# A fused retention and mixture-of-experts layer on eight cores: a new order of the first loads, layer norm inside the steps, group norm in two parts, the output projection ahead of the expert blocks, down weights gathered from fp32, x of the tail loaded elsewhere

## What was changed

SyncE loads only the parts of the constants that are needed first, starts the later x tiles once wv has landed and no longer puts an xT load in front of them. GpSimd loads the first wqk pair before wv and releases the others as the Q projections go on. Only four tiles are normalized before the steps, the other 12 inside steps 0 to 12. The one-hots and tables of the routing move from steps 24 to 27 to the output projection (the first one-hot to steps 29 and 30), and VectorE does their multiplication in GpSimd's place. The group norm is done for six pairs of heads, and then for two. All of the output projection stands ahead of the first block. The bf16 copy of the down weights in DRAM is gone: down weights are gathered from the fp32 tensor and cast by that DMA. Weights of blocks 0 to 3 are issued ahead of the first rows. The tail has six gather buffers instead of four and makes its diagonals there; ScalarE issues the loads of its x, five tiles after block 8 and 11 after blocks 74 and 75.

```diff
@@ -77,7 +78,6 @@
...
     xn_d = nc.dram_tensor("xn", [L, D], BF16, kind="Internal").ap()
-    wdb_d = nc.dram_tensor("wdb", [NE * 128, 4096], BF16, kind="Internal").ap()
     y_d = nc.dram_tensor("y", [NB * 128, D], BF16, kind="Internal").ap()
...
@@ -113,7 +113,7 @@
         SLOT0, SLOT1, SLOT2, SLOT3, SLOT4 = 14336, 20480, 8192, 26624, 32768
-        slot = [SLOT0, SLOT1, SLOT2, SLOT3, SLOT4]
+        slot = [SLOT0, SLOT1, SLOT4, SLOT3, SLOT2]
         wgu = [ab(o, 4096) for o in slot]
...
@@ -160,14 +160,15 @@
...
-        yg = [[ab((SLOT2 if i < 2 else SLOT3) + (i % 2) * 2048 + j * 512, 512) for j in range(4)] for i in range(4)]
+        yg = [[ab((SLOT1 if i < 3 else SLOT4) + (i % 3) * 2048 + j * 512, 512) for j in range(4)] for i in range(NG)]
...
@@ -246,39 +248,31 @@
             def store_xn(t):
                 sync.wait_ge(v_xn, t + 1)
-                sync.dma_start(out=xn_d[t * 128:(t + 1) * 128, :], in_=xn[t % 8]).then_inc(d_xn, 16)
+                sync.dma_start(out=xn_d[t * 128:(t + 1) * 128, :], in_=xn[t % 8]).then_inc(d_xs[t % 8], 16)
             load_x(0)
-            sync.dma_start(out=cst, in_=cst_d).then_inc(d_cst, 16)
+            sync.dma_start(out=cst[:, 0:128], in_=cst_d[:, 0:128]).then_inc(d_id, 16)
             for t in range(1, 4):
                 load_x(t)
+            sync.dma_start(out=cst[:, 128:NCST], in_=cst_d[:, 128:NCST]).then_inc(d_cst, 16)
+            sync.dma_start(out=mq_all[:, 0:512], in_=mq_d[:, 0:512]).then_inc(d_mq, 16)
+            sync.wait_ge(d_wv, 32)
+            for t in range(4, 8):
+                load_x(t)
+            sync.dma_start(out=mq_all[:, 512:2048], in_=mq_d[:, 512:2048]).then_inc(d_mq2, 16)
             sync.dma_start(out=cst2, in_=cst2_d).then_inc(d_cs2, 16)
             sync.dma_start(out=wrt, in_=wrt_d).then_inc(d_cs2, 16)
-            sync.dma_start(out=mq_all, in_=mq_d).then_inc(d_mq, 16)
-            for t in range(4, 8):
-                load_x(t)
-                store_xn(t - 4)
             load_xt(0)
             load_xt(1)
-            for t in range(8, 12):
-                load_x(t)
-                store_xn(t - 4)
-            load_xt(2)
-            load_x(12)
-            store_xn(8)
-            load_xt(3)
-            load_x(13)
-            store_xn(9)
-            load_xt(4)
-            load_x(14)
-            store_xn(10)
-            load_xt(5)
-            load_x(15)
-            store_xn(11)
-            load_xt(6)
-            for t in range(12, 16):
+            for t in range(4):
                 store_xn(t)
-            load_xt(7)
...
+            for t in range(4, 16):
+                store_xn(t)
+                if t + 4 < 16:
+                    load_x(t + 4)
+                if 2 <= t - 5 < NK:
+                    load_xt(t - 5)
...
@@ -286,18 +280,6 @@
...
                 sync.dma_start(out=y_d[b * 128:(b + 1) * 128, :], in_=yb[i % 4]).then_inc(d_ys[i % 4], 16)
-                if i == 74:
-                    sync.wait_ge(t_y, 75)
-                    for t in range(6):
-                        sync.dma_start(out=xf[t], in_=x_d[t * 128:(t + 1) * 128, :]).then_inc(d_xf[0], 16)
-                if i == 75:
-                    sync.wait_ge(t_y, 76)
-                    for t in range(6, 12):
-                        sync.dma_start(out=xf[t], in_=x_d[t * 128:(t + 1) * 128, :]).then_inc(d_xf[1], 16)
-                if i == 76:
-                    sync.wait_ge(t_y, 77)
-                    for t in range(12, 16):
-                        sync.dma_start(out=xf[t], in_=x_d[t * 128:(t + 1) * 128, :]).then_inc(d_xf[2], 16)
             for t in range(NT):
...
@@ -308,22 +290,19 @@
         def _(gpsimd):
...
                 gpsimd.memset(xb[i].bitcast(F32), 0.0).then_inc(p_ini, 1)
...
+            gpsimd.wait_ge(d_x[3], 16)
+            gpsimd.dma_start(out=wqk[0], in_=wqk_d[0:128, :]).then_inc(d_wqk[0], 16)
             for i in range(2):
...
                                  in_=wv_d[:, i * 4096:(i + 1) * 4096]).then_inc(d_wv, 16)
-            for hp in range(NP):
+            for hp in range(1, NP):
+                if hp >= 3:
+                    gpsimd.wait_ge(t_q, hp - 2)
                 gpsimd.dma_start(out=wqk[hp], in_=wqk_d[hp * 128:(hp + 1) * 128, :]).then_inc(d_wqk[hp], 16)
...
             gpsimd.dma_start(out=wout, in_=wout_d).then_inc(d_wo, 16)
-            for e in range(NE):
-                gpsimd.dma_start(out=wdb_d[e * 128:(e + 1) * 128, :],
-                                 in_=wd_d[e * 128:(e + 1) * 128, :]).then_inc(d_cv, 16)
...
-            for j in range(4):
-                gpsimd.wait_ge(v_ob, j + 1)
-                gpsimd.tensor_tensor(oneb, oneb, TKH[:, :, None].broadcast_to([128, 16, 80]),
-                                     op=ALU.mult).then_inc(p_ob, 1)
...
@@ -348,39 +327,40 @@
...
                 gpsimd.indirect_dma_start(
-                    out=wdn[s], out_offset=None, in_=wdb_d,
+                    out=wdn[s], out_offset=None, in_=wd_d,
                     in_offset=bass.IndirectOffsetOnAxis(ap=IDX[:, b:b + 1], axis=0),
...
-            gpsimd.wait_ge(v_tok, 1)
-            gpsimd.wait_ge(d_xn, 16 * NT)
-            gpsimd.wait_ge(p_ini, 4)
-            for i in range(4):
-                rows(i)
             gpsimd.wait_ge(v_idx, 1)
-            gpsimd.wait_ge(d_cv, 16 * NE)
             gpsimd.wait_ge(t_V, 2 * NT)
+            for q in range(8):
+                gpsimd.wait_ge(d_xs[q], 32)
             gate_up(0)
-            down(0)
...
             gate_up(1)
+            down(0)
             down(1)
...
-            gpsimd.wait_ge(t_tab, 4)
-            gpsimd.wait_ge(v_wj, 1)
-            gate_up(2)
-            down(2)
...
             gpsimd.wait_ge(t_o, NI)
-            for i in range(3, NS):
-                gate_up(i)
-                down(i)
+            gate_up(2)
+            down(2)
+            gate_up(3)
+            down(3)
...
+            gpsimd.wait_ge(v_tok, 1)
+            gpsimd.wait_ge(p_ini, 4)
+            for i in range(4):
+                rows(i)
+            gpsimd.wait_ge(v_wj, 1)
+            gpsimd.wait_ge(t_tab, 4)
+            gate_up(4)
+            down(4)
             for i in range(NB):
...
@@ -399,13 +379,13 @@
...
             for t in range(NT):
-                if t >= 4:
-                    gpsimd.wait_ge(t_z, t - 3)
+                if t >= NG:
+                    gpsimd.wait_ge(t_z, t - NG + 1)
                 for j in range(4):
                     gpsimd.indirect_dma_start(
-                        out=yg[t % 4][j], out_offset=None, in_=y_d,
+                        out=yg[t % NG][j], out_offset=None, in_=y_d,
                         in_offset=bass.IndirectOffsetOnAxis(ap=SLI[:, t * 4 + j:t * 4 + j + 1], axis=0)
-                    ).then_inc(d_yg[t % 4], 16)
+                    ).then_inc(d_yg[t % NG], 16)
...
@@ -465,26 +445,10 @@
-            tensor.wait_ge(v_ini, 2)
-            for t in range(5):
-                if t < 4:
-                    xn_turn(t)
-                if t == 1:
-                    tensor.wait_ge(d_wv, 32)
-                if t == 2:
-                    column_sums()
-                if t >= 1:
-                    u = t - 1
-                    for h in range(2):
-                        if u >= 2:
-                            tensor.wait_ge(a_v, 2 * (u - 2) + h + 1)
-                        v_half(u, h, (0, 3)[u % 2] + h)
...
@@ -568,38 +529,43 @@
...
-            xn_turn(4)
+            tensor.wait_ge(v_ini, 2)
+            for t in range(4):
+                xn_turn(t)
             q_project(0)
             k_project(0)
-            for i in range(NI + 1):
+            tensor.wait_ge(d_wv, 32)
+            for t in range(4):
+                for h in range(2):
+                    if t >= 2:
+                        tensor.wait_ge(a_v, 2 * (t - 2) + h + 1)
+                    v_half(t, h, (3, 6)[t % 2] + h)
+            for i in range(NI):
                 g, hp = i // 8, i % 8
...
                     q_project(i + 1)
-                if i < NI:
-                    k_turn(i)
-                    scores(i)
+                k_turn(i)
+                scores(i)
                 if i + 1 < NI:
                     k_project(i + 1)
-                if i < 24 and i % 2 == 0:
+                if i < 24 and i % 2 == 1:
                     tensor.wait_ge(v_q, i + 2)
                     v_half(4 + i // 2, 0, 0)
+                if i == 2:
+                    column_sums()
                 if 4 <= i < 12:
...
                     prefix()
-                if 25 <= i < 29:
-                    table(i - 25)
                 if i >= 1:
                     outs(i - 1)
-                if i < NI:
-                    incs(i)
+                incs(i)
+                if i < 24 and i % 2 == 1:
+                    v_half(4 + i // 2, 1, 6)
                 if i < 24 and i % 2 == 0:
-                    tensor.wait_ge(a_xt, 5 + i // 2)
-                    v_half(4 + i // 2, 1, 6)
```

(270 more changed lines are left out.)

94 lines of the change are left out of this document (37 added, 57 removed).

## The computation

```python
def _layernorm(x, axis=-1, eps=1e-5):
    m = jnp.mean(x, axis=axis, keepdims=True)
    v = jnp.var(x, axis=axis, keepdims=True)
    return (x - m) / jnp.sqrt(v + eps)

def attn(x, Wq, Wk, Wv, gn_weight, gn_bias, Wout):   # 16 heads of 64
    Q = jnp.einsum('bld,hde->bhle', x, Wq)
    K = jnp.einsum('bld,hde->bhle', x, Wk)
    V = jnp.einsum('bld,hde->bhle', x, Wv)
    Dm = _decay_mask(Lq)                             # g_h ** (l - m), l >= m
    scores = jnp.einsum('bhle,bhme->bhlm', Q, K) * Dm[None] / math.sqrt(HEAD_DIM)
    out = jnp.einsum('bhlm,bhme->bhle', scores, V)
...
    mean = jnp.mean(c, axis=(2, 3), keepdims=True)   # per head, over all positions
    var = jnp.var(c, axis=(2, 3), keepdims=True)
    c = (c - mean) / jnp.sqrt(var + EPS)
...
    c = c * gn_weight[None, :, None] + gn_bias[None, :, None]
    return c.transpose(0, 2, 1) @ Wout

def ffn(x, router_weight, router_bias, w_gate, w_up, w_down):   # E = 16, I = 512
    combine = _route(xf, router_weight, router_bias)  # sigmoid, 2 of 4 groups, top 4
    for e in range(E):
        g = xf @ w_gate[e].T
        u = xf @ w_up[e].T
        y_e = jax.nn.silu(g) * u @ w_down[e].T
        out = out + combine[:, e:e + 1] * y_e

xn = _layernorm(x)                                    # x: 8 x 2048 x 1024
return x + attn(xn, ...) * _silu(ffn(xn, ...))
```

## Where the time went without the edit

| | us |
|---|---|
| median of 3 runs | 1165.98 (1104.55 to 1173.47) |
| the profiled execution | 1104.71 |
| its span, core 1, the slowest | 1103.1 (cores 1058.4 to 1103.1) |
| mean granted TensorE clock, of full speed | 0.885 |
| first K projection on the chain of waits | 74.55 |
| first gate projection of the blocks on the chain | 409.22 |
| gate projection after the last tiles of the output projection | 516.10 |
| store of y before the gathers of the tail, in the chain | 985.35, for 12.85 |
| busy: TensorE, VectorE, ScalarE, GpSimd | 854.3, 382.9, 330.1, 341.2 |
| DMA moved | 180.27 MB, mean 163 GB/s |

### Profiler output for the unedited kernel

The page is one execution under the profiler, slowest core; times in us unless marked ns, Lnnn a source line. Parts: engine busy times, 40 slices in busy tenths (PEclk is TensorE's granted clock), DMA queues, the critical chain, the costliest instruction groups (busy, mean ns, idle before and its releaser), DMA issues.

```text
span 1103.1 us, 23290 instructions; the slowest of 8 cores (1058.4 to 1103.1 us)
## 1 busy us (share of the span) xinstructions
PE 854.3 (77%) x8794; PEld 568.9 (52%) x8794; DVE 382.9 (35%) x807; ACT 330.1 (30%) x580; POOL 341.2 (31%) x340
## 2 busy tenths in 40 slices
PE   1669367998856658879999669996999999963555
PEld 0334123444423344446888558886888888841111
DVE  2246223366576643323333112221222222211434
ACT  1225223554432240002333213332333333310111
POOL 2000000300013250102555324553555555306883
PEclk9889778998987769989999879998999999986765
DMA  9980324499999399921658994669493873996885
GB/s 187 222 264 10 125 73 148 87 118 113 116 114 106 69 186 209 193 82 50 119 155 161 225 264 87 197 136 236 109 237 122 190 190 78 227 369 214 276 274 202
DMA packets 58972, 180.27 MB, mean 163 GB/s; under 512 B 24044, under 2 KB 24300, under 8 KB 51952
## 3 DMA queue, kind: packets, MB, share of 16 engines
q0 software_dynamic: 36544, 118.58, 55.6%
q1 hardware_dynamic: 22320, 60.20, 15.4%
HBM read 528.90 MB, written 50.07 MB: 525 GB/s over the span
## 4 chain that ended last, share of the span: by engine, by line
PE 59%; DMA 17%; DVE 9%; issue 5%; POOL 5%; SPq 2%; another core or an unknown queue 1%; ACT 1%; DVEq 0%; POOLq 0%; ACTq 0%
PE parena L620 12%; PE parena L631 11%; PE parena L645 10%; DMA arena<-x 8%; DMA arena<-xn,arena 7%; PE parena L672 5%; PE parena L511 5%; POOL arena L405 4%; PE parena L432 4%; PE parena L500 3%; PE parena L609 3%; DMA arena<-y,arena 2%; DVE arena L730 1%; DVE arena L819 1%; DMA y<-arena 1%
## 5 line engine op out<-in xcount | busy, mean ns | idle before, releaser
L620 PE MATMUL parena<-arena 128*128 128x128 bf16 x2528 | 162.4, 225 | 0.0
L1065 DVE TENSOR_TENSOR arena<-arena,parena 128x512 bf16<-128x512 f32 x79 | 54.3, 687 | 297.6 <-PE parena L631 297.6
L631 PE MATMUL parena<-arena 128*128 128x128 bf16 x2528 | 157.1, 221 | 0.0
L620 PEld LDWEIGHTS parena<-arena 128*128 128x128 bf16 x2528 | 152.8, 101 | 1.2
L645 PE MATMUL parena<-arena 128*128 128x512 bf16 x632 | 149.3, 379 | 1.0 <-DVE arena L1071 1.0
L631 PEld LDWEIGHTS parena<-arena 128*128 128x128 bf16 x2528 | 147.8, 99 | 0.0
L342 POOL DMA_INDIRECT arena<-wgu,arena x79 | 78.1, 988 | 216.9 <-PE parena L631 203.2
L1218 ACT CAST arena<-parena 128x512 bf16<-128x512 f32 x79 | 46.3, 586 | 232.2 <-PE parena L645 232.2
L334 POOL DMA_INDIRECT arena<-xn,arena x79 | 79.3, 1004 | 83.7 <-PE parena L609 44.2
L709 PE MATMUL parena<-arena 128*128 128x512 bf16 x128 | 50.7, 568 | 62.0 <-DMA arena<-y,arena 60.6
L350 POOL DMA_INDIRECT arena<-wdb,arena x79 | 78.2, 990 | 57.6 <-PE parena L609 46.2
(11 more groups left out here) (126 smaller groups left out, 818.4 us busy)
## 6 DMA issues: line engine op xcount, KB each, us to landing
y<-arena SPq DMA_DIRECT2D x79, 256.0 KB
arena<-x SPq DMA_DIRECT2D x32, 512.0 KB, 13.3
wdb<-wd POOLq DMA_DIRECT2D x16, 1024.0 KB, 95.6
arena<-xT SPq DMA_DIRECT2D x8, 1024.0 KB, 6.4
out<-arena SPq DMA_DIRECT2D x16, 512.0 KB, 4.4
arena<-wqk POOLq DMA_DIRECT2D x8, 512.0 KB, 40.8
xn<-arena SPq DMA_DIRECT2D x16, 256.0 KB, 8.8
arena<-wv POOLq DMA_DIRECT2D x2, 1024.0 KB, 19.3
```

The lines of the kernel that those rows point to most:

```text
L620: mm = tensor.matmul(bank(0, 128, f * 128), wgu[s][:, k * 512 + f * 128:k * 512 + (f + 1) * 128], xt[i % 2][:, k * 128:(k + 1) * 128], sta ...
L631: mm = tensor.matmul(bank(1, 128, f * 128), wgu[s][:, 4096 + k * 512 + f * 128:4096 + k * 512 + (f + 1) * 128], xt[i % 2][:, k * 128:(k + ...
```

## A guess before measuring

Five places, each with its own bound (x loads queued behind xT, one-hots, output projection, blocks' DMA, tail): -56 -25 -20 +20 -15 = -96 from 1104.7, about 1009; overlap makes it 1015 us, range 975 to 1070.

## On the chip

New time over old: 0.9334, so faster.

Measured in one series with the kernel before, the changed kernel takes 0.9334 of its time, 95% interval 0.9298 to 0.937: a median of 1035.28 us, at best 1031.47, where the kernel before had 1102.21 at best. So it is 6.7% faster; 1015 us (8%) was forecast.

A forecast was written before the change was run, and what follows sets the result against it.

The forecast's parts named there:

- overlap of the savings: Whole kernel: the summed terms give about 1009 us; savings that overlap make it 1015.
- held steps: K projections from 103.32 to 188.07 us: x loads queue behind waiting xT loads; 17.0 us each becomes about 8.5, 42 less.
- An earlier start by fewer bytes ahead: Before step 0, first K projection at about 74 us: fewer bytes ahead of it start the steps some 14 us earlier.
- One-hots out of steps 24 to 31: Steps 24 to 31: moving the one-hots beside the output projection takes off about 25 us.
- The passing to GpSimd: Steps 24 to 31: TensorE, VectorE and GpSimd pass the one-hots to each other; within the 25 us term.
- Output projection ahead of the blocks: Output projection and five blocks, 409 to 516 us: weights fetched during the last steps remove most of the hole, 20 us less.
- Blocks: Expert blocks: fp32 down weights double that load's source bytes where weights and rows queue together; holes grow by 20 us in all.
- The copy lay beside computing: The bf16 copy of the down weights disappears, but lay beside computing; no saving entered the sum.
- Tail: GpSimd's 64 gathers at the end: two more buffers, and x loads off the store's queue, save 15 us.

## Looking back

### Why the prediction was right, and where its sum was off

The forecast was faster by 8%, 1015 us, in a range of 975 to 1070; measured were 1035 us, 6.7% faster. The main cause of the gain is that loads of x no longer stand behind waiting xT loads in SyncE's queue: with that alone the kernel before took 0.962 of its time. The largest miss is in the blocks, which gave back 28 to 49 us where 20 were forecast, half of it or more through the gather of down weights from fp32 (23, 13 and 26 us on three cores).

The parts ahead of the blocks were forecast at -101 us (42 + 14 + 25 + 20), and the trace of core 1 has -101.0: the fifth block's gate projection came at 510.2 us before and comes at 409.2. That the two agree to the microsecond is luck. The terms came out at 42.3, 23.4, 24.5 and 13.9 us, and steps that the sum left out took 3.1 us more. The 6 us that the forecast took off for an overlap of the savings came from no row either.

- **The main cause of the gain, held steps: right, in size too.** The step was: x tiles stood in SyncE's queue behind xT loads that wait for routing matmuls, five steps took 17.0 us each, freed ones would take 8.5, 42 us less. After, the same five took 42.4 us instead of 84.7 (numbers 5 to 10 of the 32, on core 1). With only those loads reordered in the kernel before, they took 42.0 us, the last K projection came 43.9 us earlier and the kernel ran at 0.962 of its time. That is 3.8 of the 6.7%.
- **An earlier start by fewer bytes ahead: right in direction, under-sized, and the reason was wrong in the main.** 14 us were forecast, for a first K projection that was put at about 74 us; that one is the second, and the first came at 58.9. The second came 23.4 us earlier (74.5 to 51.1). But with wv, wqk and x tiles 4 to 7 loaded in their old order, the changed kernel kept its time (0.9332 against 0.9334) and that projection moved by 2.6 us, no more than between runs that share the start. With the layer norm of x tiles 4 to 7 besides put ahead of step 0 again, it moved by a further 15.2 us; the medians, 1036 and 1051 us, are of different series. What held the start for most of it was a dependency: the kernel before waited for x tiles that landed late (33.51 us on its chain of waits) ahead of work that did not need them. The last 5.6 us stay open; the constants, which were not put back, may have a part in them.
- **One-hots out of steps 24 to 31: right.** Forecast 25 us. From K projection 24 to 31 it took 80.2 us and takes 55.7. With the one-hots put back, all on VectorE, the stretch took 78.4 us: VectorE's work on the chain is enough to hold the steps. The passing to GpSimd that the forecast named beside it had a price of its own in the kernel before: four copies of VectorE took 2.3 us instead of 0.19 while GpSimd multiplied, 8.7 us in all. 6.3 us return in the output projection, which now holds that work.
- **Output projection ahead of the blocks: right, over-sized.** Forecast 20 us, got 13.9 (from the last K projection to the fifth gate projection 122.0 us before, 108.1 after). This part was not tried alone.
- **Blocks: right in direction, under-sized.** Forecast 20 us more. From the fifth gate projection to the last it was 27.6 us more on core 1, 36.6 on core 3 and 49.3 on core 0. In the profiled executions core 0 gained only 49 us in all (1080.8 to 1031.7) and core 1 84 (1103.1 to 1018.8), and as the slowest core sets the time, about 73 us came out (1104.7 in the profiled execution before, 1031.5 at best after), not 96. A single core moves by 10 us and more between executions of one kernel (core 1 of the changed one ended between 1007.5 and 1033.7 us), so the split by cores is rough. Shown as a cause is the gather from fp32: with the bf16 copy put back, that stretch fell by 23, 13 and 26 us on cores 0, 1 and 3, the wait for rows fell by 15.5 and 11.7 us on cores 0 and 1, and the kernel ran at 0.9168 of the one before; with the fp32 gather alone put into the kernel before, it got 3.6% slower and core 0's wait for rows went from 27.6 to 79.0 us. The mechanism, as the trace shows it, is the shared queue: at 512 us a 256 KB gather of rows landed 42.18 us after its issue, behind weight loads of the same queue, which held the DMA engines for 92.5% of that stretch. The other 26, 15 and 10 us of the loss stay open. That the new order brings the weight loads of the slots closer together would fit, but was not tried.
- **The copy lay beside computing: right.** With it put back, TensorE was busy for 34.76 of 40 us at 160 to 200 us as without it, at a DMA share of 1.05 instead of 0.07. It cost 3.4 us in 14 steps and 5.7 in the output projection, and its removal won nothing in all: with it the median was 1018 us, 17 less.
- **Tail: right, over-sized.** Forecast 15 us. From the last gate projection to the end it takes 115.4 us instead of 126.3 on core 1, 10.9 less, and 8.5 less on core 0. On core 1, 6.6 us of it come ahead of the first gather, where the last store of y takes 6.96 us on the chain instead of 12.85, which fits x loads that left its queue; 4.3 us come behind it. The 64 gathers are still issued for 68.8 us (72.8 before), about 1.07 us each, and the chain now runs through them from 919 to 1004 us, so more buffers have little left to shorten. None of this part was tried alone.

### What to carry to other kernels

Look in each in-order queue for an issue that stands behind a wait of another stream: six reordered DMA issues gave 3.8% here. Ask what the first step needs before you count the bytes ahead of it. Convert weights once in a stretch that does not wait for the DMA, and charge the bytes of a repeated gather to every small gather that shares its queue: removing work that was hidden won nothing here, and doubled the source bytes of the down weights where small gathers already waited in the queue.

### What the runs showed of the hardware that was not expected

A copy with a cast at a DMA share of 0.95 to 1.05 over more than 100 us (160 to 280 us) cost TensorE 3 us in 14 steps (121.0 against 117.6 us). Holes cost more than their length: in 550 to 600 us of core 1 after the change TensorE was busy for 32 of 50 us at a mean clock of 0.77 of full speed, against 0.89 in the 50 us ahead, and the first gate projection behind a wait for rows of 9 us took 3.41 us for its 32 matmuls where one in a full stretch took 1.79, near the ratio of TensorE's two levels (1.2 and 2.4 GHz). And an engine off the critical path can stretch one on it: a 128x64 fp32 copy of VectorE, 0.19 us otherwise, took 2.3 us in each of the four steps in which GpSimd's multiplication ran beside it, and ended with it.
